# Attention rows of the long tiles: one exponential a row, wider copies of P, products with V a slot later, and the row minimum on GpSimd

## The diff under test

In the long tiles the exponential is one instruction a row, where it was two pieces (2048 columns and the rest). T and A work on groups of two pairs; one copy of up to 512 words a partition moves a group, always on ScalarE. The products of a group are issued in the slot after its transposes. GpSimd takes the minimum over a row's chunks (VectorE's third chunk starts from the first chunk's minimum where there are four), and its scaling of a unit's heads follows in fixed slots. The sum over pieces, `lsum`, is gone: the reciprocal reads `lp`. The short tiles keep their widths, their alternation of copies, and VectorE's minimum. The order of a unit's DMA transposes stays; their waits on products count groups.

```diff
-PAIR_UNIT = [u for u in range(NU) for _ in range(U_PAIR[u])]
+U_GRP = [(U_PAIR[u] + 1) // 2 if u < 32 else U_PAIR[u] for u in range(NU)]
+def group_pairs(g):
+    u = GRP_UNIT[g]
+    j = g - GRP0[u]
+    return range(2 * j, min(2 * j + 2, U_PAIR[u])) if u < 32 else range(j, j + 1)
 def on_dve(g):
-    return g % 4 == 3
+    return g >= GRP0[32] and g % 4 == 3
-def pieces(n):
-    if n <= 17:
-        return [(0, 128 * n)]
-    return [(0, 2048), (2048, 128 * n)]
...
+        if _s <= 133:
+            end = GRP0[u] + U_GRP[u] * quarter // 4
+            late = [("A", x) for x in range(_av, end)]
+            _av = end
     m = sorted([((i + 0.45) / len(q), e) for i, e in enumerate(q)]
                + [((i + 0.5) / len(p), e) for i, e in enumerate(p)]
+               + [((i + 1.3) / (len(late) + 0.3), e) for i, e in enumerate(late)]
...
# TensorE, A: the products of all pairs of the group, after one wait
+                        for j in group_pairs(e):
+                            n = pair_rows(u, j)
+                            c0 = 256 * (j - group_pairs(e)[0])
+                            both = bf(PTs[e % 4][:n, c0:c0 + w]).rearrange(
+                                "p (q t) -> p q t", t=2)
...
# ScalarE
-                    sc.wait_ge(vM, s + 1)
+                if s < 128:
+                    sc.wait_ge(gM, s + 1)
+                else:
+                    sc.wait_ge(vM, s - 127)
...
-                                    accum_out=lp[:, u % 2, hh, x:x + 1])
+                              accum_out=lp[:, u % 2, hh:hh + 1]).then_inc(aE, 1)
...
-                    sc.activation(PTs[e % 4][:n, :w], pt(e)[:n, :w], AF.Copy).then_inc(aEv, 1)
+                    n, w = group_box(e)
+                    sc.activation(PTs[e % 4][:n, :w], pt(e)[:n, :w], AF.Copy).then_inc(aEv, 1)
# VectorE
-                v.wait_ge(vL, u + 1)
-                v.reciprocal(rr[:, u % 2, :], lsum[:, u % 2, :]).then_inc(vRc, 1)
+                v.wait_ge(aE, 4 * u + 4)
+                v.reciprocal(rr[:, u % 2, :], lp[:, u % 2, :]).then_inc(vRc, 1)
...
+                        if s < 128 and e == 2 and U_CH[u] == 4:
+                            v.wait_ge(vS, n - 1)
+                            begin = mm[:, s % 4, 0:1]
                         v.tensor_scalar(S_row(s)[:, 1024 * e:1024 * e + wid],
-                                        sbuf2(n)[:, :wid], -SCALE, None, ALU.mult, ALU.min,
+                                        sbuf2(n)[:, :wid], -SCALE, begin, ALU.mult, ALU.min,
                                         accum_out=mm[:, s % 4, e:e + 1]).then_inc(vS, 1)
...
-                if s < NROW:
+                if 128 <= s < NROW:
                     v.wait_ge(vS, CH0[s + 1])
                     v.tensor_reduce(mneg[:, s % 4:s % 4 + 1], mm[:, s % 4, :U_CH[u]], AX.X,
                                     ALU.min).then_inc(vM, 1)
# GpSimd
+            for s in range(128):
+                c = U_CH[s // 4] - 3
+                gp.wait_ge(vS, CH0[s + 1])
+                gp.tensor_scalar(mneg[:, s % 4:s % 4 + 1], mm[:, s % 4, c:c + 1],
+                                 mm[:, s % 4, c + 1:c + 2], mm[:, s % 4, c + 2:c + 3],
+                                 ALU.min, ALU.min).then_inc(gM, 1)
+                if s >= 10 and (s - 10) % 4 == 0:
+                    scale_heads((s - 10) // 4)
```

More of the change, by code:

```diff
@@ L69 @@
     CH0.append(CH0[-1] + U_CH[_r // 4])
-PAIR0 = [0]
+U_GRP = [(U_PAIR[u] + 1) // 2 if u < 32 else U_PAIR[u] for u in range(NU)]
+GRP0 = [0]
 for _u in range(NU):
-    PAIR0.append(PAIR0[-1] + U_PAIR[_u])
-NPAIR = PAIR0[-1]
-PAIR_UNIT = [u for u in range(NU) for _ in range(U_PAIR[u])]
+    GRP0.append(GRP0[-1] + U_GRP[_u])
+NGRP = GRP0[-1]
+GRP_UNIT = [u for u in range(NU) for _ in range(U_GRP[u])]
+def group_pairs(g):
+    u = GRP_UNIT[g]
+    j = g - GRP0[u]
+    return range(2 * j, min(2 * j + 2, U_PAIR[u])) if u < 32 else range(j, j + 1)
 def on_dve(g):
-    return g % 4 == 3
-T_BANK = [(4, 5, 7)[g % 3] if g < PAIR0[32] else 4 + g % 2 for g in range(NPAIR)]
+    return g >= GRP0[32] and g % 4 == 3
+T_BANK = [(4, 5, 7)[g % 3] if g < GRP0[32] else 4 + g % 2 for g in range(NGRP)]
 T_PREV = [max([f for f in range(max(0, g - 4), g) if T_BANK[f] == T_BANK[g]], default=None)
-          for g in range(NPAIR)]
+          for g in range(NGRP)]
 DVE_EV, ACT_EV = [0], [0]
-for _g in range(NPAIR):
+for _g in range(NGRP):
     DVE_EV.append(DVE_EV[-1] + on_dve(_g))
@@ L120 @@
 PLAN = []
+_av = 0
 for _s in range(NROW + 9):
@@ L123 @@
     p = []
+    late = []
     if _s >= 5:
@@ L126 @@
         if u < NU:
-            a = U_PAIR[u] * quarter // 4
-            b = U_PAIR[u] * (quarter + 1) // 4
-            p = [("T", PAIR0[u] + x) for x in range(a, b)]
+            a = U_GRP[u] * quarter // 4
+            b = U_GRP[u] * (quarter + 1) // 4
+            p = [("T", GRP0[u] + x) for x in range(a, b)]
+        if _s <= 133:
+            end = GRP0[u] + U_GRP[u] * quarter // 4
+            late = [("A", x) for x in range(_av, end)]
+            _av = end
     m = sorted([((i + 0.45) / len(q), e) for i, e in enumerate(q)]
                + [((i + 0.5) / len(p), e) for i, e in enumerate(p)]
+               + [((i + 1.3) / (len(late) + 0.3), e) for i, e in enumerate(late)]
                + [((i + 0.6) / W_SLOT.count(_s), ("W", W_SLOT.index(_s) + i))
@@ L136 @@
         row.append(e)
-        if e[0] == "T" and e[1] >= 2:
-            row.append(("A", e[1] - 2))
+        if e[0] == "T" and GRP_UNIT[e[1]] >= 32:
+            row += [("A", x) for x in range(_av, e[1] - 1)] if _s > 133 else []
+            _av = max(_av, e[1] - 1) if _s > 133 else _av
     if _s == NROW + 8:
-        row += [("A", NPAIR - 2), ("A", NPAIR - 1)]
+        row += [("A", x) for x in range(_av, NGRP)]
     PLAN.append(row)
@@ L238, in build_program @@
     mneg = sb("mneg", 206.5625, [128, 4], F32)
-    lp = sb("lp", 207.75, [128, 2, 4, 3], F32)
-    lsum = sb("lsum", 206.6875, [128, 2, 4], F32)
+    lp = sb("lp", 207.75, [128, 2, 4], F32)
     rr = sb("rr", 206.75, [128, 2, 4], F32)
@@ L276, in build_program @@
     dPT, dPT1, tH1 = sem("dPT"), sem("dPT1"), sem("tH1")
-    gLp = sem("gLp")
+    gLp, gM = sem("gLp"), sem("gM")
     gNeg = sem("gNeg")
@@ L282, in build_program @@
     tQK, tT, tAV = sem("tQK"), sem("tT"), sem("tAV")
-    vS, vM, vL, vRc, vEv = sem("vS"), sem("vM"), sem("vL"), sem("vRc"), sem("vEv")
+    vS, vM, vRc, vEv = sem("vS"), sem("vM"), sem("vRc"), sem("vEv")
     aE, aEv = sem("aE"), sem("aEv")
@@ L365, in pt, with pair_rows, group_box @@
             return bank(T_BANK[g])
-        def pair_rows(g):
-            u = PAIR_UNIT[g]
-            return 64 * min(2, U_BLK[u] - 2 * (g - PAIR0[u]))
+        def pair_rows(u, j):
+            return 64 * min(2, U_BLK[u] - 2 * j)
+        def group_box(g):
+            u, js = GRP_UNIT[g], group_pairs(g)
+            return pair_rows(u, js[0]), (256 if u < 32 else 512) * len(js)
         @blk.tensor
@@ L446, in _ @@
                     elif kind == "T":
-                        u = PAIR_UNIT[e]
-                        if e == PAIR0[u]:
+                        u = GRP_UNIT[e]
+                        if e == GRP0[u]:
                             te.wait_ge(aE, 4 * u + 4)
@@ L455, in _ @@
                                 te.wait_ge(aEv, ACT_EV[f + 1])
-                        j, n = e - PAIR0[u], pair_rows(e)
                         if e == 0:
@@ L459, in _ @@
                         h0 = 2 if u < 32 else 0
[L460 to L465, removed]
+                        for j in group_pairs(e):
+                            n = pair_rows(u, j)
+                            for hh in range(h0, 4):
+                                c0 = 256 * (j - group_pairs(e)[0]) + 128 * (hh - h0)
+                                ins = te.transpose(
+                                    pt(e)[:n, c0:c0 + 128],
+                                    P_row(4 * u + hh).ap().bitcast(F32)[:, 128 * j:128 * j + n],
+                                    identf[:])
                         ins.then_inc(tT, 1)
@@ L488, in _ @@
                             te.wait_ge(aEv, ACT_EV[e + 1])
-                        if e == PAIR0[u] and u >= 1:
+                        if e == GRP0[u] and u >= 1:
                             te.wait_ge(aO, u)
-                        j, n = e - PAIR0[u], pair_rows(e)
+                        if u < 32 and e == GRP0[u]:
+                            te.wait_ge(dPT, 16 * (u + 1))
+                            te.wait_ge(dPT1, 16 * (u + 1))
                         g = u % 4
                         w = 256 if u < 32 else 512
-                        both = bf(PTs[e % 4][:n, :w]).rearrange("p (q t) -> p q t", t=2)
@@ L495, in _ @@
[L495 to L520, removed]
+                        for j in group_pairs(e):
+                            n = pair_rows(u, j)
+                            c0 = 256 * (j - group_pairs(e)[0])
+                            both = bf(PTs[e % 4][:n, c0:c0 + w]).rearrange(
```

(111 more changed lines are left out.)

## What the kernel has to compute

```python
scores = jnp.einsum('bhqd,bhkd->bhqk', q, k) * scale
mask = iq >= ik - WIN                  # causal, plus 128 keys ahead
scores = jnp.where(mask, scores, -inf)
attn = jax.nn.softmax(scores, axis=-1)
out = jnp.einsum('bhqk,bhkd->bhqd', attn, v)
```

## The kernel as it stood

| | before |
|---|---|
| median of 3 runs | 3532.63 us |
| profiled execution (span, slowest core) | 3539.8 us |
| spans of the 8 cores | 3524.0 to 3539.8 us |
| TensorE busy | 3302.9 us (93%) |
| VectorE busy | 2343.4 us (66%) |
| ScalarE busy | 1122.3 us (32%) |
| GpSimd busy | 120.0 us (3%) |
| mean granted TensorE clock, die 0 / die 1 | 0.989 / 0.988 |

### One profiled run, no edit

The page is one execution under the profiler, slowest core; times in us unless marked ns, Lnnn a source line. Parts: engine busy times, 40 slices in busy tenths (PEclk is TensorE's granted clock), DMA queues, the critical chain, the costliest instruction groups (busy, mean ns, idle before and its releaser), DMA issues.

```text
span 3539.8 us, 55306 instructions; the slowest of 8 cores (3524.0 to 3539.8 us)
## 1 busy us (share of the span) xinstructions
PE 3302.9 (93%) x18759; PEld 1777.2 (50%) x19096; DVE 2343.4 (66%) x4751; ACT 1122.3 (32%) x1736; POOL 120.0 (3%) x106
## 2 busy tenths in 40 slices
PE   6999988888888899889999999999999999999996
PEld 2776655666565555444444444444444444444442
DVE  2665679889888776557655556555576766655556
ACT  0000048889998766534100000000011111200103
POOL 0000000000012011100000000000000000000000
PEclk9999989999999999999999999999999999999998
DMA  9623236656767955688111111321222222211114
GB/s 164 122 60 69 51 74 112 113 116 119 121 121 114 147 107 106 121 226 276 57 39 39 39 39 37 73 76 60 63 98 85 84 102 84 75 51 39 60 39 166
DMA packets 378225, 331.51 MB, mean 94 GB/s; under 512 B 290656, under 2 KB 301024, under 8 KB 368096
## 3 DMA queue, kind: packets, MB, share of 16 engines
q1 hardware_dynamic: 370080, 290.21, 33.7%
q0 software_dynamic: 7872, 37.75, 6.9%
HBM read 238.13 MB, written 71.43 MB: 87 GB/s over the span
## 4 chain that ended last, share of the span: by engine, by line
PE 82%; issue 6%; DMA 4%; DVE 4%; ACT 3%; another core or an unknown queue 0%; SPq 0%; DVEq 0%; POOL 0%; ACTq 0%; POOLq 0%
PE ps L579 34%; PE ps L594 16%; PE ps L406 6%; PE ps L436 5%; PE ps L515 4%; PE ps L462 4%; PE ps L401 3%; PE ps L395 3%; PE ps L478 2%; DMA rd<-rr 2%; DVE Sbig L844 1%; PE ps L503 1%; DMA x2d<-r 1%; PE ps L518 1%; ACT PTs L674 1%
## 5 line engine op out<-in xcount | busy, mean ns | idle before, releaser
L579 PE MATMUL ps<-x2T,dec 128*128 128x512 bf16 x5519 | 1213.0, 380 | 11.5 <-DVE yst L1047 2.8
L579 PEld LDWEIGHTS ps<-x2T,dec 128*128 128x128 bf16 x5632 | 551.6, 98 | 672.2 <-issue 10.1
L594 PE MATMUL ps<-dec,hT 128*128 128x512 bf16 x2603 | 573.7, 379 | 11.7 <-DVE hT L1030 3.2
L844 DVE TENSOR_SCALAR_CACHE_REDUCE Sbig<-ps 128x1024 f32<-128x1024 f32 (+3 forms) x464 | 508.5, 1122 | 58.7 <-PE ps L436 25.7
L594 PEld LDWEIGHTS ps<-dec,hT 128*128 128x128 bf16 x2656 | 259.3, 98 | 326.1 <-issue 18.2
L900 DVE TENSOR_SCALAR dec<-X 128x512 uint16<-128x512 uint16 x792 | 183.5, 288 | 349.6 <-PE ps L594 214.2
L751 ACT ACTIVATE sil<-ps 128x512 f32<-128x512 f32 x176 | 95.7, 595 | 968.0 <-PE ps L579 961.8
L436 PE MATMUL ps<-K,Qt 128*128 128x512 bf16 (+3 forms) x1168 | 360.6, 369 | 35.1 <-DVE Sbig L844 23.8
L643 ACT ACTIVATE Pbig<-Sbig,mneg 128x2048 bf16<-128x2048 f32 x192 | 333.0, 1735 | 37.2 <-DVE mneg L869 35.6
L515 PE MATMUL ps<-PTs,V 128*128 128x256 bf16 (+3 forms) x1190 | 297.6, 310 | 47.5 <-ACT Oraw L663 32.2
L912 DVE TENSOR_TENSOR dec<-dec,X 128x2048 bf16<-128x2048 f16 x264 | 323.5, 1225 | 27.4
(11 more groups left out here) (107 smaller groups left out, 3005.8 us busy)
## 6 DMA issues: line engine op xcount, KB each, us to landing
X<-units_in SPq DMA_DIRECT2D x264, 256.0 KB, 2.7
Rsb<-rd SPq DMA_DIRECT2D x64, 256.0 KB, 5.8
xs<-x_in POOLq DMA_DIRECT2D x7, 2048.0 KB, 19.7
x2d<-r SPq DMA_DIRECT2D x12, 1024.0 KB, 9.8
wq<-wq_in POOLq DMA_DIRECT2D x4, 2048.0 KB, 84.3
qd<-Qst SPq DMA_DIRECT2D x64, 128.0 KB, 1.9
Qt<-qd SPq DMA_DIRECT2D x16, 512.0 KB, 7.3
ond<-Ost SPq DMA_DIRECT2D x16, 512.0 KB, 7.0
```

The lines of the kernel that those rows point to most:

```text
L579: ins = te.matmul(bank(4 * (m % 2) + 2 * up + half), wt[:, n, 128 * b:128 * b + 128], x2T[:, 4 * n + b, 512 * half:512 * half + 512], star ...
L594: ins = te.matmul(bank(tt), hT[:, 11 * n + b, 128 * tt:128 * tt + 128], wt[:, n, :], start=(b == 0 and n == 0), stop=(b == 10 and n == 3))
L844: v.tensor_scalar(S_row(s)[:, 1024 * e:1024 * e + wid], sbuf2(n)[:, :wid], -SCALE, None, ALU.mult, ALU.min, accum_out=mm[:, s % 4, e:e + 1 ...
```

## On the chip

The kernel now needs 1.1% less time.

| | before | after |
|---|---|---|
| median of all executions | 3535.52 us (3530.5 to 3811.11, 4) | 3497.86 us (3480.31 to 3504.84, 4) |
| ratio to before | | 0.989, 95% interval 0.9872 to 0.9907 |
| profiled execution, slowest core | 3539.8 us (core 6) | 3503.2 us (core 3) |
| spans of the 8 cores | 3524.0 to 3539.8 us | 3471.3 to 3503.2 us |
| long rows, median of 8 cores | 626.1 us | 584.8 us |

The kernel is 1.1% faster.

What follows compares the result with a forecast made beforehand. The prediction took the long rows to be bound some ten per cent over the busiest of three engines sharing a round. TensorE's 528 us at 90% gives 587 us, 34 less, so 3533 - 34 = 3499 us, between 3478 and 3526.

Steps and rivals of the forecast that it cites:

- The sum, 34 us off the long rows and 3499 us in all: Long rows: a stage of 587 us, 34 us less than now; the rest has the same work, so 3533 - 34 = 3499.
- the share assumed for the busiest engine, 90%: Long rows: with TensorE at 528 us and the other two near 500, 90% busy gives a stage of 587 us.
- ScalarE from 560 to about 515 us: Long rows: one exponential saves 58 us; copies go from 116 to 130 us; ScalarE's net work falls to about 515 us.
- One exponential instead of two saves about 0.45 us a row: Long rows, ScalarE: one piece costs about 0.38 us before its first column, its accumulator read 0.19; saving 58 us in all.
- VectorE from 555 to about 490 us: Long rows: VectorE loses 104 copies of 0.42 us, 43 us, and reductions to GpSimd, perhaps 20 more.
- TensorE becomes the busiest engine: Long rows: TensorE's work stays at 528 us, above ScalarE at about 515 and VectorE at about 490.
- Products a slot later remove most of 40 us of waits: Long rows: ahead of products with V, TensorE waited 26.7 us for the output copy, 13.4 for copies of P; most goes.
- The danger: the hop over GpSimd and the later transposes cost 0.5 us a row: Long rows: 64 us over 128 rows against 34 gained, ending about 3563 us; slower by over 0.2% had chance 0.10.
- The rest of the program stays: Outside the long rows the program has the same work, so only the 34 us come off 3533 us.

## Review

### Why the prediction was right, and which of its steps were not

The cause of the measured gain: the 128 long rows take 584.8 us where they took 626.1 (medians of the cores), mainly because each row's exponential is one instruction, and that pays only because the products with V now come a slot later. With the exponential put back into two pieces alone, the long rows took 616.1 us: the merging is worth 31 of the 41 us. With one exponential as the only change to the old kernel they took 742.4 us, 116 more than the old kernel's. The other 10 us come with the later products, the wide copies and the minimum on GpSimd together; how they divide stays open, except that the minimum probably has no share in them.

**The sum, 34 us off the long rows and 3499 us in all.** Measured: 35.7 us on the slowest cores, 3497.86 us in all. The closeness is partly luck. Two savings were put too big, and the share assumed for the busiest engine, 90%, came in (528 of 588.7 us for TensorE, 534 for the ScalarE that was in fact the busiest, 91%). That share is no constant of the stage: the busiest engine has 92% with the exponential alone in two pieces, but 80% with the products early as well, 76% with one exponential on the old kernel, and 69% with only the products early (core 6).

**ScalarE from 560 to about 515 us.** Mis-sized: it has 534 (558 to 534 over the full stretch). The step that failed is "One exponential instead of two saves about 0.45 us a row", with the copies costed by duration as well. Mean durations of back-to-back instructions overlap by about 0.1 us. By starts a row of 3584 columns saves 0.32 us, about 40 us in 128 rows, and the copies (313 narrow ones at 0.27 us; then 208 wide ones at 0.48 and 12 narrow ones) cost some 19 us more, which makes 21 us less work, near the 25 measured. The run with two pieces again gives the first term as 35 us (533.7 to 568.7 on core 6) and so leaves about 10 for the copies. The Trainium skill states this overlap, about 93 ns between back-to-back activations, in "ScalarE: Activation LUTs", section "What ACT_TABLE_LOAD costs"; the trace agrees, with copies that last 0.36 us and start 0.27 us apart. With each wide copy split into two the long rows grew by only 7 us, where the durations promised 31 us of work.

**VectorE from 555 to about 490 us.** Mis-sized: 507.6 (from 558 over the full stretch). With the minimum put back on VectorE its work was 522.7 us. So 104 copies and the sum over pieces were worth 35 us, where their durations add up to 48: again durations that overlap. The move of the minimum was worth 15: its 128 reductions have some 20, but the third chunk of 80 rows, which starts from the first one's minimum, takes 1283 ns where the plain one's median is 1219, 5 us in all.

**TensorE becomes the busiest engine.** Not quite: its 528 us stand beside 534 on ScalarE. That ScalarE was still on the path is shown by the two pieces: 35 us of work put back cost 31 us of time.

**Products a slot later remove most of 40 us of waits.** The waits in front of the products with `PTs` fell from 40.9 to 14.1 us, and those of the `Td1h` products, which the forecast did not count, from 12.5 to 2.8; the wait for a free score buffer took some back, 39.3 us where it was 27.2. But the forecast took this as the order's whole worth, and in this lies its weak step. The order's worth is what it prevents. With the products early again and the single exponential kept, the long rows took 837.2 us and the kernel 3746.91 us, slower than before by 6%: the copies stand behind up to 4.0 us of exponential, TensorE stands in front of the copies, the scores stand behind the products, and the next exponential behind the scores. The prediction has the merging and the order as two gains side by side, and nothing for their dependence: the merging could not have been had without the order. The order could be had without the merging, for with two pieces and late products the long rows took 616.1 us, not more than the old 626.1.

**The danger: the hop over GpSimd and the later transposes cost 0.5 us a row.** The hop is real, 0.74 us from the last chunk to the exponential where it was 0.40 in the rows read, 0.74 and 0.47 by the medians of core 6. With the minimum back on VectorE the long rows took 578.7 us, 6 less, at a kernel ratio of 0.9844 (0.9815 to 0.9872). So this part of the change was no gain, but its cost, 6 us in a spread of 14 between the cores of that run, was about a tenth of the 64 us feared. ScalarE's waits for the DMA transposes, which did not show among the long waits of before, came to 13.2 us on core 3 (9.5 and 3.7), small as well.

**The rest of the program stays.** Nearly: the short rows' median went from 398.6 to 391.6 us, but on cores 2 and 3 of the profiled execution they took 413.6 and 411.6, and these two were the slowest cores. On core 3 some of it was a granted clock of 0.91 from 1150 to 1190 us, where core 6 had 1.00. No run was made for the 7 us or for the two cores' 20 us; their cause stays open.

### What to carry to other kernels

On an engine that works in order, a longer instruction is paid by whoever waits for what is queued behind it. Before merging two instructions, find the consumers of the next results in the queue and move them past the merged one first. Here the merging alone cost the old kernel 116 us; with the consumers moved it gained 31. A trial of the merging alone would have thrown it away. Cost an instruction by the distance between starts, not by its mean duration; do not carry a busy share from one order of the work to another; and look at the hand-over as well when a small operation moves to another engine.

### What the runs showed of the hardware

ScalarE's exponential over strided columns (the rows for the DMA transpose) was slower than over contiguous ones: with one exponential alone on the old kernel, core 6 shows 4.01 us for the last strided row of a unit with 4096 columns and 3.71 for the contiguous row that follows:

```profile
691.73 4.01 ACT L641 ACTIVATE Pbig<-Sbig,mneg 128x4096 bf16<-128x4096 f32 x1 [3.22 <-DVE mneg L867]
...
699.30 3.71 ACT L641 ACTIVATE Pbig<-Sbig,mneg 128x4096 bf16<-128x4096 f32 x1 [2.67 <-DVE mneg L867]
```
On GpSimd a minimum over three single columns took 0.36 us, against 0.15 for VectorE's reduction of four.

TensorE's granted clock fell where the engines took turns. In the changed kernel with the products early again, stretches of 5 us on core 7:

```profile
740.00:745.00 5.00, 2.45 (x21) 1.64 (x19) 2.44 (x4) 4.02 (x4) 0.00 (x0) 1.00 0.39 74
745.00:750.00 5.00, 3.19 (x25) 1.92 (x21) 4.79 (x9) 2.84 (x1) 0.36 (x1) 1.00 0.03 4
750.00:755.00 5.00, 2.46 (x16) 1.73 (x17) 0.00 (x0) 2.68 (x5) 0.00 (x0) 0.78 0.46 107
755.00:760.00 5.00, 4.15 (x34) 2.92 (x32) 3.97 (x7) 2.64 (x1) 0.36 (x1) 0.88 1.00 176
```

TensorE was busy 2.45 and 3.19 of 5 us, and then 2.46 at a mean clock of 0.78, a stretch partly at 2.4 and partly at 1.2 GHz. Over the whole long stretch of core 6 the mean was 0.91, where the changed kernel had 0.97; one exponential alone on the old kernel gave 0.92. The Trainium skill has this direction in "TensorE: Matmul & The Clock Gate", section "Part 1: The HAM clock gate", where activity releases the throttle and idling brings it back. The trace agrees in direction, 0.91 against 0.97, but not every wait costs clock: with two pieces and the products early TensorE idled 167 of 708 us and kept 0.97.
